# A graph network on one core: the first node phase rebuilt around a turned input, and neighbour sums scattered into node order

**Profiler page.** How to read it: one execution, slowest core, us unless ns; L and a number is a source line. 1 busy time by engine, 2 the same in 40 slices (tenths; PEclk the granted TensorE clock), 3 DMA queues, 4 the chain that set the end, 5 groups by cost and what they waited for, 6 DMA issues and landing times. The chain is left out here.

```text
span 1772.1 us, 30537 instructions
## 1 busy us (share of the span) xinstructions
PE 1464.6 (83%) x6654; PEld 1109.9 (63%) x6654; DVE 1317.9 (74%) x3397; ACT 895.8 (51%) x2091; POOL 969.1 (55%) x1440
## 2 busy tenths in 40 slices
PE   2759997878787659999999949994999999299993
PEld 1348875555555448878788837663788887266661
DVE  8969868878788858867777748884455555979994
ACT  2312126666666631138788857774333333246664
POOL 2743328888888733325555547885433330047775
PEclk9769999999999969999999979997999999599996
DMA  2046544555555445449999965564687774023332
GB/s 107 2 149 198 164 135 141 168 170 167 171 170 171 139 166 183 163 157 321 316 314 327 309 244 169 181 186 155 219 248 238 246 240 143 0 67 110 108 115 79
DMA packets 143605, 312.54 MB, mean 176 GB/s; under 512 B 20145, under 2 KB 25305, under 8 KB 143301
## 3 DMA queue, kind: packets, MB, share of 16 engines
q1 hardware_dynamic: 100836, 181.02, 30.2%
q0 software_dynamic: 42720, 130.99, 24.6%
HBM read 192.88 MB, written 123.98 MB: 179 GB/s over the span
## 5 line engine op out<-in xcount | busy, mean ns | idle before, releaser
L692 PE MATMUL pp_n<-w_hi,x_hi 128*128 128x512 f32 x632 | 263.1, 416 | 42.6 <-DVE y L1087 39.1
L692 PE MATMUL pp_n<-w_hi,x_lo 128*128 128x512 f32 x632 | 249.5, 395 | 0.0
L692 PE MATMUL pp_n<-w_lo,x_hi 128*128 128x512 f32 x632 | 249.4, 395 | 0.0
L666 POOL DMA_INDIRECT g<-neigh_rows,cur_n x158 | 157.5, 997 | 130.0 <-POOL cur_n L657 125.6
L692 PE MATMUL pp_e<-w_hi,edge_hi 128*128 128x512 f32 x480 | 201.9, 421 | 7.9 <-DVE y L858 7.5
L692 PE MATMUL pp_e<-w_hi,edge_lo 128*128 128x512 f32 x480 | 191.2, 398 | 0.0
L692 PE MATMUL pp_e<-w_lo,edge_hi 128*128 128x512 f32 x480 | 191.2, 398 | 0.0
L796 ACT ACTIVATE edge_hi<-sums 128x512 fp32r<-128x512 f32 x120 | 75.3, 628 | 225.1 <-DVE sums L829 224.9
L829 DVE TENSOR_TENSOR_SCAN sums<-same_run,sums,pt_e 128x128 f32<-128x128 f32 (+1 forms) x468 | 185.5, 457 | 1.9 <-PE pt_e L888 0.2
L692 PEld LDWEIGHTS pp_n<-w_hi,x_hi 128*128 128x128 f32 x632 | 118.7, 188 | 80.2 <-DVE x_lo L1066 40.5
L1066 DVE TENSOR_TENSOR x_lo<-pt_n,x_hi 128x512 fp32r<-128x512 f32 x158 | 108.6, 688 | 66.6 <-ACT x_hi L1041 66.6
(11 more groups left out here) (208 smaller groups left out, 4130.8 us busy)
## 6 DMA issues: line engine op xcount, KB each, us to landing
values<-done SPq DMA_DIRECT2D x234, 256.0 KB, 4.2
neigh_rows<-rows SPq DMA_DIRECT2D x80, 256.0 KB, 2.0
x<-in_x SPq DMA_DIRECT2D x78, 256.0 KB, 2.9
x<-values SPq DMA_DIRECT2D x78, 256.0 KB, 4.1
pair<-values SPq DMA_DIRECT2D x39, 512.0 KB, 5.1
out_x<-pair SPq DMA_DIRECT2D x39, 512.0 KB, 3.9
w_stage<-in_L_gnn_W SPq DMA_DIRECT2D x3, 1024.0 KB, 5.5
node_row<-sorted_src_row SPq DMA_DIRECT2D x40, 64.5 KB, 3.1
```

Source lines behind the costliest of these rows:

```text
L666: nc.gpsimd.indirect_dma_start(to[:, t.slot, :], None, x_dram, bass.IndirectOffsetOnAxis(ap=cur[:, t.slot:t.slot + 1], axis=0))\
L692: last = nc.tensor.matmul(bank, a[:, c, :], w[slot][:, c, w_cols], start=(c == 0 and a is hi and w is w_hi), stop=(c == DC - 1 and a is lo))
```

**Timings so far.**

- time, median of 3 runs (lowest, highest): 1778.28 us (1772.44, 1779.35)
- span of the profiled execution: 1772.1 us
- PE / VectorE / ScalarE / POOL busy, share of the span: 83% / 74% / 51% / 55%
- preparation; edge phase of layer 0; its node phase: about 0 to 112, 112 to 250, 250 to 612 us
- edge phase of layer 1; its node phase: about 640 to 775, 775 to 1040 us

**Computes.**

```python
# x: 10000 x 512 float32; 5000 edges (src, dst); weights 512 x 512
def layer0(h):
    msg = h[dst] @ W_neigh.T + b_neigh
    neigh = segment_sum(msg, src) / max(degree(src), 1)
    out = relu(h @ W_self.T + b_self + neigh)
    return layernorm(h + out) * gamma + beta
x = layernorm(x + layer0(x))
x = layernorm(x + relu(x @ self_w.T + self_b + segment_sum(x[dst], src) @ neigh_w.T + neigh_b))   # layer 1
x = layernorm(x + segment_sum(x[dst] * edge_weight, src) @ weight.T)                              # layer 2
x = layernorm(x + attention_over_edges(x, W))                                                    # layer 3
```

**Modification.** The host also passes in x turned in blocks of 128 x 128 (`x_turned`). Layer 0 gets its own node phase: it loads the turned tile beside x, takes the high part from it on ScalarE and the low part on POOL, and keeps y in the product's PSUM bank (four banks instead of two). The small operations of the inner norm of tile t and the outer norm of tile t-2 are done in pairs of columns, and POOL does the final scaling. The neighbour sums of layers 0 and 1 go by an indirect scatter into an array with a row for every node, filled beforehand with the rows for nodes without edges; both node phases load them as plain tiles in place of POOL's gather. The diff, cut:

```diff
-    neigh_rows = nc.dram_tensor("neigh_rows", [EP + 1, D], F32, kind="Internal").ap()
+    neigh_rows = [nc.dram_tensor(f"neigh_rows{k}", [NT * P, D], F32, kind="Internal").ap() for k in range(2)]
...
                 first_weights.load(sp)
+                sp.dma_start(fill_row[:], b_self0.partition_broadcast(P)).then_inc(fill_in, 16)
+                sp.wait_ge(fill_in, 16)
+                sp.dma_start(neigh_rows[0].rearrange("(k p) d -> p k d", p=P),
+                             fill_row[:].unsqueeze(1).to_broadcast([P, NT, D])).then_inc(fill_stored[0], 16)
...
 # edge phase, sync
-                def store(t):
-                    sp.wait_ge(rows_done.sem, rows_done.upto(t))
-                    sp.dma_start(neigh_rows[bass.ds(t.times(P), P), :], rows[:, t.slot, :])\
-                        .then_inc(rows_stored.sem(t), 16)
...
+                if by_degree:
...
+                    sp.wait_ge(fill_made, 1)
+                    sp.dma_start(neigh_rows[1].rearrange("(k p) d -> p k d", p=P),
+                                 fill_row[:].unsqueeze(1).to_broadcast([P, NT, D])).then_inc(fill_stored[1], 16)
+                if not to_nodes:
+                    sp.wait_ge(summed.sem, summed.all(ET // 4))
+                    load_first(sp)
...
 # edge phase, gpsimd
-                    in_steps(pool, ET, [(0, pick_neighbour), (0, gather)])
+                    pool.wait_ge(fill_stored[layer], 16)
+                    in_steps(pool, ET, [(0, pick_neighbour), (0, gather), (5, lambda t: pick_last(pool, t)),
+                                        (5, scatter)])
...
 # edge phase, vector
                 if layer == 0:
+                    dve.wait_ge(fill_in, 48)
+                    dve.wait_ge(fill_stored[0], 16)
+                    nc.vector.tensor_tensor(fill_row[:], bias_next[:, 0, :], bias_next[:, 1, :], ALU.add)\
+                        .then_inc(fill_made, 1)
                     dve.wait_ge(rows_in, 16)
...
+        def inner_node_programs(ph, y_dram, slot, jobs):
+            LATER = 2
...
+            bank = [pb(f"py_n0{k}", [P, D], F32, ph) for k in range(4)]
...
+                # gpsimd
+                def low(t):
+                    pool.wait_ge(node_high_done.sem, node_high_done.upto(t))
...
+                    nc.gpsimd.tensor_tensor(lo[:, t.slot], xt[:, t.slot], hi[:, t.slot].bitcast(F32), ALU.subtract)\
+                        .then_inc(node_low_done.sem, 1)
+                def add_beta(t):
...
+                    nc.gpsimd.tensor_tensor(xb[:, t.slot, :], xs[:, t.slot, :], gamma_beta[:, 1, :], ALU.add)\
+                        .then_inc(x_plus_beta.sem, 1)
+                def apply(t):
...
+                    nc.gpsimd.tensor_scalar(done[:, t.slot, :], y2[:, t.slot, :], column(t, RSTD2, LATER),
+                                            column(t, SHIFT2, LATER), ALU.mult, ALU.add).then_inc(applied.sem, 1)
+                in_steps(pool, NT, [(0, low), (7, apply), (2, add_beta)])
...
+                in_steps(act, NT, [(0, high), (3, inner_squares), (5, outer_squares), (3, stds, True),
+                                   (5, split_weights)], LATER)
...
+                # vector
+                def residual(t):
...
+                    nc.vector.scalar_tensor_tensor(
+                        bank[t.slot][:], bank[t.slot][:], 0.0, xs[:, t.slot, :], ALU.max, ALU.add,
+                        accum_out=column(t, SUM1)).then_inc(y_done.sem, 1)
+                def rstds(t):
...
+                    nc.vector.reciprocal(column(t, RSTD1, 0, 2), column(t, STD1, 0, 2)).then_inc(rstds_done.sem, 1)
+                def shifts(t):
...
+                    nc.vector.scalar_tensor_tensor(column(t, NEG_MEAN1, 0, 2), column(t, SUM1, 0, 2), -1.0 / D, pair,
+                                                   ALU.mult, ALU.mult).then_inc(shifts_done.sem, 1)
+                def center(t):
...
+                    nc.vector.scalar_tensor_tensor(bank[t.slot][:], bank[t.slot][:], column(t, NEG_MEAN1),
+                                                   gamma_beta[:, 0, :], ALU.add, ALU.mult).then_inc(centered.sem, 1)
+                def outer(t):
...
+                    nc.vector.scalar_tensor_tensor(
+                        y2[:, t.slot, :], bank[t.slot][:], column(t, RSTD1), xb[:, t.slot, :], ALU.mult, ALU.add,
+                        accum_out=column(t, SUM2, LATER)).then_inc(outer_done.sem, 1)
+                in_steps(dve, NT, [(2, preact), (4, rstds, True), (2, residual), (4, shifts, True), (4, center),
+                                   (4, outer), (6, weights.early(weights.low_chunk, dve))], LATER)
...
+                def product(t):
+                    pe.wait_ge(node_low_done.sem, node_low_done.upto(t))
+                    if t.has(UNROLL):
+                        pe.wait_ge(outer_done.sem, outer_done.upto(t, UNROLL))
+                    split_product(bank[t.slot][:], hi[:, t.slot], lo[:, t.slot], slot)\
+                        .then_inc(node_product_done.sem, 1)
+                in_steps(pe, NT, [(1, product)])
...
 # node phase of layer 1
-                    in_steps(pool, NT, [(0, fetch), (5, apply_twice)])
+                in_steps(pool, NT, [(5, apply_twice)])
-                in_steps(sp, NT, [(0, load_next), (3, load_weights), (11 if inner else 7, store)])
+                in_steps(sp, NT, [(0, load_sums), (0, load_next), (3, load_weights), (7, store)])
...
 # host
+    turned = turned.reshape(tiles, P, d // P, P).transpose(0, 3, 2, 1).reshape(tiles * P, d)
```

More of the change, by code:

```diff
@@ L76, in close, with in_steps @@
         self.bases = [v for _, v in self.used(n)]
-def in_steps(eng, n, stages):
-    deepest = max(lag for lag, _ in stages)
+def in_steps(eng, n, stages, more=0):
+    deepest = max(lag for lag, *_ in stages)
     first = -(-(deepest + UNROLL) // UNROLL)
@@ L87, in straight @@
         for s in steps:
-            for lag, stage in stages:
-                if 0 <= s - lag < n:
+            for lag, stage, *longer in stages:
+                if 0 <= s - lag < n + (more if longer else 0):
                     stage(Tile(0, s - lag))
     if last - first < 2:
-        straight(range(n + deepest))
+        straight(range(n + more + deepest))
         return
@@ L97, in in_steps, with build @@
         for j in range(UNROLL):
-            for lag, stage in stages:
+            for lag, stage, *_ in stages:
                 stage(Tile(i, j - lag))
-    straight(range(last * UNROLL, n + deepest))
-def build(nc, x, src, dst, edge_weight, w_self0, b_self0, w_neigh0, b_neigh0, gamma, beta,
+    straight(range(last * UNROLL, n + more + deepest))
+def build(nc, x, x_turned, src, dst, edge_weight, w_self0, b_self0, w_neigh0, b_neigh0, gamma, beta,
           w_self1, b_self1, w_neigh1, b_neigh1, w_neigh2, w_qkv, out):
@@ L157, in build @@
         last_idx = sb("last_idx", [P, ET], I32)
-        node_idx = sb("node_idx", [P, NT], I32)
+        fill_row = sb("fill_row", [P, D], F32)
         var_term = sb("var_term", [P, 3], F32)
@@ L167, in build @@
         rows_in = sem("rows_in")
+        fill_in = sem("fill_in")
+        fill_made = sem("fill_made")
+        fill_stored = [sem(f"fill_stored{k}") for k in range(2)]
         weight_landed = sem("weight_landed")
@@ L668, in gather_rows, with scatter_steps @@
                 .then_inc(landed.sem(t), 16)
-        def scatter_steps(norm, cur, done, y_dram):
+        def scatter_steps(ready, cur, done, y_dram):
             def pick_last(eng, t):
@@ L678, in scatter @@
             def scatter(t):
-                nc.gpsimd.wait_ge(norm.applied.sem, norm.applied.upto(t))
+                nc.gpsimd.wait_ge(ready.sem, ready.upto(t))
                 index_ready(nc.gpsimd, t, last_picked)
@@ L710, in edge_programs @@
             bias = sb(f"bias_e{layer}", [P, D], F32, ph)
+            if by_degree:
+                bias_next = sb("bias_next", [P, 2, D], F32, ph)
             turned_bank = [pb(f"pt_e{layer}{k}", [P, DC, P], F32, ph) for k in range(2)]
@@ L713, in edge_programs @@
             product_bank = [pb(f"pp_e{layer}{k}", [P, D], F32, ph) for k in range(2)]
+            cur_last = sb(f"cur_last{layer}", [P, UNROLL], I32, ph)
             if to_nodes:
@@ L716, in edge_programs @@
                 cur_own = sb(f"cur_own{layer}", [P, UNROLL], I32, ph)
-                cur_last = sb(f"cur_last{layer}", [P, UNROLL], I32, ph)
                 y = sb(f"y{layer}", [P, UNROLL, D], F32, ph)
@@ L726, in edge_programs @@
                 norm = norm_steps(norm_outer, y, y_done, stats, junk, lambda t: rows[:, t.slot, :], rows_free)
-                pick_last, scatter = scatter_steps(norm_outer, cur_last, rows, y_dram)
+                pick_last, scatter = scatter_steps(norm_outer.applied, cur_last, rows, y_dram)
+            else:
+                pick_last, scatter = scatter_steps(rows_done, cur_last, rows, neigh_rows[layer])
             weights = WeightSplit(ph, jobs)
@@ L748, in load_weights @@
                             late_weights.load(sp)
```

(98 more changed lines are left out.)

170 lines of the change are left out of this document (136 added, 34 removed).

**Estimate beforehand.** Layer 0's node phase was taken as bound by four limits between 3.0 and 3.3 us a tile, 3.6 us with handshakes: 83 us less, minus 5 us for the fills, makes 78 us less, so 1700 us, range 1668 to 1738.

**Effect.** Change in run time: +1.2%.

The changed kernel takes 1798.45 us (1794.13 to 1803.18), the kernel before 1777.01 us beside it: a ratio of 1.0116, with a 95% interval of 1.009 to 1.0142. It is 21 us slower. Its profiled execution spans 1796.3 us.

What follows compares the result with a forecast made beforehand.

Steps and rivals of the forecast that it cites:

- The first node phase: Layer 0's node phase: 79 tiles go from 4.65 us to 3.6 us with handshakes, 83 us less.
- The limits: Layer 0's node phase: four limits (VectorE, POOL, TensorE, transfers) lie between 3.0 and 3.3 us a tile.
- 3.3 forecast: Layer 0's node phase, POOL: a subtraction shaped like xb, xb and the final apply, 1.28 + 1.28 + 0.76 = 3.3 us.
- reckoned at 3.2 us a tile: Layer 0's node phase, VectorE: left near 3.2 us without turns, x_lo, one reciprocal and the x_hi wait.
- the paired shift: Layer 0's node phase: one operation added to VectorE, with no size of its own stated.
- The second node phase: Held by TensorE and DMA, so losing POOL's gather there is worth little.
- an idle POOL: Edge phases: held by TensorE, 25.0 of 25 us busy; their scatters go on POOL, taken as idle.
- charged 5 us: Both fills: the first fits into the preparation, the second runs beside layer 0's gathers; 5 us in all.
- The strongest way to a slower kernel: Half-rate fills delay preparation and starve gathers by 40 us each, POOL needs 4.6 us a tile: near 1800 us; slower: 0.05.
- the 66 us reckoned: Each fill: writes 20.7 MB, 66 us at the second node phase's 315 GB/s.

**Why the prediction was wrong.**

It forecast 1700 us, 78 us less; the kernel got 21 us slower. **The main cause is POOL's time per tile in the edge phases of layers 0 and 1**: with the scatter's index copy and issue added to the gather's, POOL repeats every 4.1 to 4.3 us, over TensorE's 3.2 us, and takes the place of TensorE as the limit. With both index copies moved to VectorE and the scatter two steps later, and everything else of the change kept, both edge phases fell from 177.9 and 161.4 us to 125 us each, and the kernel from 1798.45 to 1718.24 us, a ratio of 0.967 to the kernel before and inside the forecast's range of 1668 to 1738 us. The later scatter alone left a steady tile at 4.26 us.

**The first node phase: right, with some luck in the terms.** The prediction said that a tile would go from 4.65 us to 3.6 us, for 83 us less. The rebuilt phase starts 79 preactivations from 326.7 to 601.4 us, 3.52 us apart, and the stretch around it is 82 us shorter. The limits meet there as said: VectorE is busy 245.95 of 260 us, POOL 238.66, TensorE 226.24. These groups of instructions of the changed kernel, 400 to 590 us, show the terms (count, busy us and mean ns of one, idle time before and what ended it).

```profile
L1008 POOL TENSOR_TENSOR xb<-xs,gamma_beta 128x512 f32<-128x512 f32 x55 | 71.2, 1295 | 0.0
L1001 POOL TENSOR_TENSOR xt_lo<-xt,xt_hi 128x512 fp32r<-128x512 f32 x54 | 70.0, 1296 | 12.7 <-ACT xt_hi L1027 12.0 <-DVE stats_inner L1090 0.2
L1016 POOL TENSOR_SCALAR done_inner<-y_outer,stats_inner 128x512 f32<-128x512 f32 x54 | 41.7, 772 | 0.0
L1096 DVE SCALAR_TENSOR_TENSOR py_n<-py_n,stats_inner,gamma_beta 128x512 f32<-128x512 f32 x54 | 41.0, 759 | 1.9
...
L1090 DVE SCALAR_TENSOR_TENSOR stats_inner<-stats_inner 128x2 f32<-128x2 f32 x55 | 27.2, 495 | 0.0
```

POOL's three operations take 1.30 + 1.30 + 0.77 = 3.37 us, against 3.3 forecast. On VectorE, reckoned at 3.2 us a tile and busy 3.3, two sizes were off in opposite ways and partly cancel: centering is 0.4 us shorter than before the change (0.76 in place of 1.15 us), which the prediction did not count, and the paired shift, for which its sum leaves about 0.25 us, takes 0.5 us for 128 x 2 elements.

**The second node phase: right.** It was said to gain little from losing POOL's gather, since TensorE and the transfers hold it. It changed by 1 us, with TensorE busy 228.96 of 230 us.

**The edge phases: the step that failed.** The prediction held that they stay with TensorE and put the scatters on "an idle POOL", at no cost. POOL's busy time does look idle, 9 of 25 us in layer 0's edge phase before the change. But an index copy of 0.2 us is followed by a gap of 0.8 us before the transfer that uses it, which counts as neither busy nor free. With it POOL was engaged for 2.0 of 3.2 us a tile, and a second copy, gap and issue add 2.1 to 2.3. The sum is 4.1 to 4.3 us. Moving the scatter two steps later in POOL's order gave 36 us back (1762.6 us), chiefly where the fill made gathers slow, but a steady tile still took 4.26 us; with one copy moved to VectorE, POOL's period was 3.5 to 3.7 us and the kernel took 1768.97 us.

**The fills: their length right, their price too low.** The prediction let the first fit into the preparation, ran the second beside layer 0's gathers and charged 5 us. The changed kernel without the fills (and with the sums left out of its output) took 1777.5 us, 21 us less. About 12 us of that lies ahead of layer 0's first row, 12 us in its edge phase, with differences of a few microseconds elsewhere. The first fill does not fit free into the preparation: beside it the scatters that sort the edges land in up to 7.1 us, in place of at most 2.9, ScalarE waits 11.1 us for them, and the sorted records are loaded back at 109.1 us in place of 98.4, and at 98.6 without the fills. Apart from the fills themselves, the prediction put nothing for VectorE's wait of 5.8 us for the second fill's biases at the head of layer 0; the first row stays 5.6 us later without them. In the edge phase the gathers land later. The view of the gathered tile says so, 130 to 190 us, here with both copies on VectorE and the fill beside it:

```profile
DMA to landing us min/median/max: 7.2/7.8/9.7
```

And without the fills:

```profile
DMA to landing us min/median/max: 3.3/3.5/7.0
```

From the first row to the last, a gather that lands in 7.8 us instead of 3.5 costs nothing when it is issued early (125.0 us with the fill, 124.8 without), and 12 us when POOL issues it late (177.9 and 165.8 us with both copies on POOL).

**What stays open.** From 130 to 195 us, during the fill, the changed kernel's TensorE waited 17 us for gathers and had a granted clock of 0.78 on average, so it ran partly at the lower of its two levels (1.2 GHz, not 2.4); in the run with the later scatter the clock was 1.00 there. That run gained 26 us in layer 0's edge phase and 9 us in layer 1's, which has no fill beside it; how much of the difference is the clock and how much the late gathers was not separated. TensorE was only 71% busy from 150 to 175 us, at a clock of 0.75, so the clock alone did not set the pace there. The strongest way to a slower kernel that the prediction named was another: fills at half the rate, 40 us lost to each, and a node phase at 4.6 us a tile. By its own terms that ends near 1777 + 40 + 40 - 4 = 1853 us and not near 1800, so the measured 1798 us is no sign of it. The two fills in fact landed in 57.5 and 67.6 us, near the 66 us reckoned.

**What to carry to other kernels.**

Before work goes to an engine that looks idle, add up its period in the stage from the timeline, with the gaps between an instruction and its own successor, and compare that with the limiting engine's period: here 9 of 25 us busy meant 2.0 of 3.2 us taken. An indirect transfer with its index copy on POOL took 2.0 to 2.3 us of POOL here, without the copy 1.3 us; VectorE had room for both copies (busy 61 of 70 us with them), and moving them took 80 us off, together with the later scatter. And a gain in one stage is not safe before the stages that feed it have been summed again with what they now do.

**What the runs showed of the hardware.**

An indirect transfer on POOL started 0.81 to 0.91 us after the end of a copy on POOL of the index that it reads, though the copy takes 0.2 us. A copy on VectorE did not shorten this: with both copies there, the scatter started 0.86 to 0.93 us after the end of VectorE's copy in all but one of the 80 tiles of the two edge phases. What moving a copy gives is that POOL can work in the meantime: where VectorE's copy had ended 0.9 us or more before POOL was free (most scatters with one copy moved, the gathers with both), the transfer came 0.30 to 0.33 us after the one before it. The rows that the scatter reads were ready less than 0.1 us before the index, so these tiles don't tell the two apart.

Centering on VectorE took 1.15 us (mean of 79 tiles; 0.73 to 2.06) with both large operands in SBUF, and 0.76 us in every tile once y lay in PSUM, while POOL worked on SBUF beside both; the result moved to PSUM too. The page "SBUF — State Buffer" of the Trainium skill, section "SBUF: two separate sides", says that VectorE and GpSimd share one pair of ports, and that a VectorE operation with two SBUF inputs and a GpSimd operation that reads SBUF shut each other out for a whole instruction, the first to start having the ports. The two durations agree with that, and so does the paired shift, which took 0.5 us on average from 400 to 590 us, and 0.16 to 1.04 us from tile to tile, for 2 elements a partition beside a POOL that was 92% busy. Not every operation with two SBUF inputs was held up: the one after centering took 0.74 to 0.75 us in all 79 tiles of the kernel before. No run here takes POOL's work away to show it by itself.
